# One-core fusion block: biases by DMA instead of GpSimd broadcasts, the channel scales' root first, the second FFN weights made in iteration 0, and a new order table

## The chip, the core and the metric

One core of a Trainium2 chip runs the whole program. The metric is the device time of that core in microseconds (us), from start to end of one execution; lower is better. The engines are PE (TensorE), DVE (VectorE), ACT (ScalarE), POOL (GpSimd) and SP (SyncE, which here only issues DMAs).

## What is computed

For each of 32 images (256 x 256) with 77 text rows of 256:

```
edge  = clip(|x[r,c] - x[r+1,c+1]| + |x[r+1,c] - x[r,c+1]|, 0, 1)      # 256 tokens of 256
h     = concat(edge, txt)                                            # S = 333 tokens, D = 256
h     = h + attention(layernorm(h))       # 16 heads of 16, bias -slope[head] * |i - j|, W_qkv, W_out
g     = layernorm(h)
r     = relu(g @ (tern(w_fc) * scale1).T + gate * (g @ v.T @ fast_b.T @ u.T))    # 1024 hidden
h     = h + (r * r) @ (tern(w_proj) * scale2).T
```

`tern` rounds each weight over its row's mean size to -1, 0 or 1. The ternary weights, the low-rank correction and a scaling of the q and k channels (a square root of a ratio of bounds) are made on the chip, once, from the raw weights.

## The kernel before, in words

**The frame.** Every engine runs the same list of iterations, -1 to 33. `iterations` writes -1, 0 and 1 and the last four out and makes a loop of 2 to 29. Iteration n does parts of several images at once (`parts_of`): "own" (scores and values of image n), "next" (layer norm, qkv of image n + 1), "prev" (projection and FFN of image n - 1), "late" (the end of image n - 2) and "load". Iteration -1 also has the part "weights", and no exp units, but the first four pairs' max units (steps 8 to 15).

**The order.** `ORDER` is a table written out by hand: 16 steps, two for each of 8 pairs of heads. Each step has three score units, 0, 1 and 2, and between them names of general pieces. All compute engines walk through it in its order, each doing its share of a name. In an even step the units are max (slot 0), exp (slot 1), max (slot 2); in an odd one exp (slot 0), max (slot 1), exp (slot 2) (`UNITS`). Max units run four pairs ahead of the exps: PE writes scores to a PSUM slot (L1018), DVE adds the distance bias and takes the row maximum (L819). In an exp unit PE writes scores with the row maximum in (L1018, L1023) and ACT takes the exp (L634). Each slot must be emptied before PE fills it again. So must the two PSUM banks of the general pieces; `BANK_OF` deals the names to them, `fill` waits for `drained`, and whoever evacuates a bank raises it.

**Names that matter here.** `xt` transposes the normalised rows; `qk0` to `qk3` are the q and k products (ACT evacuates them with scale and bias, L596), `*high0` and `*high1` split them into fp16 parts on DVE (L927) and POOL makes the low parts (L542). `v01`, `v2` are the values, `proj0`, `proj1` the projection (DVE, L911, L915), `*split` prepares the row maxima of a group of four heads (DVE, L842, L844), `mt0` to `mt3` transpose them (PE, ACT). `ffn0` to `ffn7` are the hidden rows, relu on ACT (even) and DVE (odd, L920); `*square0` to `*square6` square them on ACT (L671, L672), `*round2`, `*round6` round on DVE (L955) and POOL subtracts for the low half (L512), four times an iteration. `y0` to `y2` need all four.

**SP's queue.** q_aug and k_aug, the operands of the score units, are filled by DMA: `load_aug` issues 12 a group of heads (8 of the high parts, 4 of the low ones), four groups an iteration (L421), and `load_max` two for the row maxima of a group (L428). SP does them in one fixed order: images, maxima of group 1, v_sb, output, group 0, maxima of group 2, h_old, group 1, maxima of group 3, text, group 2, maxima of group 0, group 3. Group 0 waits for `*high0`, and the maxima of group 2 stand behind it. The exp unit of step 8 is the first that reads them.

**Startup.** SP issues the first image and all weights. POOL does image tokens and the first norm's scale, then broadcasts two bias rows and the gate over the partitions (L581, L583), then takes the root (L585). From the root DVE makes qk_scale and the scaled bias; ACT waits for that ahead of its first iteration. Iteration -1 makes the weights: `low_bv`, `low01` to `low67` (low-rank part, PE and DVE), `*scales1`, `*tern0` to `*tern3`, `w1t0` to `w1t3` (first FFN weights), `*wo`, and `*scales2`, `*proj0`, `*proj1`, `scale2`, `w2t0` to `w2t3` (second FFN weights).

Of the kernel before, what the change touches and what calls it, by code (L numbers as in the profile page):

```python
# [16 lines left out]
B, IMG, TXT, D = 32, 256, 77, 256  # L17
S = IMG + TXT
P = 128
# [63 lines left out]
    "xt0 otok3 mt1 ont1 qk1 proj0 qk2 mt2 otok0 x2t0 ffn1 pv1 mt3 otok1 v2 ffn5 ffn7 pv2 otok2 y0 low_bv low01 low23 low45 scale2 w1t3 w2t3".split(),  # L83
    "pv3 y2 xt1 qk0 proj1 pv0 qk3 v01 x2t1 ffn0 ffn2 ffn3 ffn4 ffn6 ont0 mt0 y1 low67 w1t0 w1t1 w1t2 w2t0 w2t1 w2t2".split(),
# [3 lines left out]

def part_of(name):
    return PART_OF[name] if name in PART_OF else PART_OF[name.rstrip("0123456789")]  # L90

# [18 lines left out]
def parts_of(it):  # L110

    if not isinstance(it, int):
        return ("own", "prev", "late", "next", "load")
    here = (("own", 0 <= it < B), ("prev", 1 <= it <= B), ("late", 2 <= it <= B + 1), ("next", it < B - 1),
            ("load", it < B - 2), ("weights", it == -1))
    return tuple(p for p, on in here if on)
# [55 lines left out]
def early_fusion_kernel(nc, x, txt, wqkvT, bqk, q_scale, bv, woT, bo, fast_bT, w_fc, w_proj, uT, v, gate, q_rows,  # L172
                        k_rows, blocks_in, out):
    ctx = ExitStack()
    with ctx:
# [69 lines left out]
        with ExitStack() as scratch:  # L245
# [7 lines left out]
            bias_row = early("bias_row", [1, 2 * D + 1])  # L253
# [28 lines left out]
        ffn_loaded = sem("ffn_loaded")  # L282
        rows_loaded = sem("rows_loaded")
# [4 lines left out]
        rows_ready = sem("rows_ready")  # L288
# [93 lines left out]
        def _(sp):  # L382
# [12 lines left out]
            def load_weights():  # L395
# [12 lines left out]
                sp.dma_start(w2_nat[:, :, :], w_proj.rearrange("(c p) m -> p c m", p=P)).then_inc(ffn_loaded, 16)  # L408
# [3 lines left out]
                sp.dma_start(low_bT, fast_bT).then_inc(ffn_loaded, 16)  # L412

# [76 lines left out]
        def _(pool):  # L490
# [54 lines left out]
            def body(it):  # L545
# [10 lines left out]
                if has("load", it):  # L556
                    sum_edges(it + 2)
# [8 lines left out]
                if has("load", it):  # L566
                    image_tokens(it + 2)
# [12 lines left out]
            pool.wait_ge(qkv_loaded, 16 * 7)  # L580
            pool.partition_broadcast(bias_bc[:, :, :].rearrange("p a d -> p (a d)"), bias_row[:, 0:2 * D],  # L581
# [660 lines left out]
```

## Time and profile before

| what | us |
|---|---|
| median of 3 runs (1754.25 to 1755.96) | 1755.03 |
| the profiled execution's own time | 1753.38 |
| its span in the trace | 1751.6 |

The profile is of one execution. Its span is 1.8 us under that execution's own time and that is 1.65 under the median; differences worked out in the trace are added to the median. Times in rows are from the span's start. In the profile busy PE is modelled from starts and is not PE at its peak, and "issue" as a releaser means that the engine waited for nothing that the profile shows.

### The profile page before, as it was taken

The numbers are of one execution on the slowest core, as the hardware profiler recorded it, in microseconds if no ns is written. First come the engines' busy times: TensorE is split into PE (matmuls) and PEld (weight loads), VectorE is DVE, ScalarE is ACT, GpSimd is POOL, SyncE is SP. The second block draws the span as 40 slices with busy tenths as digits, with TensorE's granted clock in tenths as the row PEclk, the third lists the DMA queues.
The fourth block names the chain that finished last, engine by engine and source line by source line (L and its number), as shares of the span: only waits on it lengthen the run. The fifth ranks groups of instructions, "written<-read, shape, count | busy, mean of one in ns | idle before, by whom it ended". The sixth has DMA issues, their size and how long they took to land.

```text
span 1751.6 us, 53264 instructions
## 1 busy us (share of the span) xinstructions
PE 1599.0 (91%) x15622; PEld 1152.9 (66%) x15622; DVE 1322.9 (76%) x4840; ACT 1115.5 (64%) x2666; POOL 656.8 (37%) x523
## 2 busy tenths in 40 slices
PE   2688999999999999999999999999999999999985
PEld 1446667666666766767676666767666676676654
DVE  3867787778778777877787787788777877877742
ACT  1157666667666666766666667666666666667662
POOL 2223334434433444443334344333434433343222
PEclk9669999999999999999999999999999999999998
DMA  3112222112222121222212112221211222221100
GB/s 108 26 59 63 72 67 61 57 47 67 69 68 68 60 69 35 68 69 69 68 60 67 45 59 69 67 69 59 68 45 59 68 68 69 67 60 58 34 37 16
DMA packets 119746, 105.53 MB, mean 60 GB/s; under 512 B 29848, under 2 KB 110922, under 8 KB 119710
## 3 DMA queue, kind: packets, MB, share of 16 engines
q1 hardware_dynamic: 119710, 105.07, 19.5%
q8 instruction: 20, 0.33, 0.1%
q14 instruction: 16, 0.13, 0.0%
HBM read 22.88 MB, written 10.91 MB: 19 GB/s over the span
## 4 chain that ended last, share of the span: by engine, by line
PE 60%; SPq 14%; DVE 8%; issue 7%; DMA 4%; POOL 3%; ACT 3%; DVEq 0%; POOLq 0%; ACTq 0%
PE bank L1069 36%; SPq L421 13%; PE slot L1018 10%; PE bank L1042 7%; POOL act_T_low L512 3%; DMA q_aug<-max_rows 3%; DVE slot L819 2%; PE bank L1061 2%; PE bank L1079 2%; PE bank L1053 1%; PE slot L1023 1%; SPq L428 1%; DVE h_mid L911 1%; ACT qk L596 1%; DVE qk_parts L927 1%
## 5 line engine op out<-in xcount | busy, mean ns | idle before, releaser
L819 DVE CUSTOM_DVE_ANT_0 slot<-slot,dist 128x333 f32<-128x333 f32 (+1 forms) x1536 | 738.1, 528 | 118.6 <-PE slot L1018 103.6
L634 ACT ACTIVATE probsT<-slot 128x333 f32<-128x333 f32 (+1 forms) x1536 | 578.4, 441 | 141.3 <-PE slot L1023 139.7
L512 POOL TENSOR_TENSOR act_T_low<-relu_T,act_T_high 128x666 fp32r<-128x666 f32 x128 | 206.0, 1609 | 212.2 <-ACT relu_T L672 145.5
L1018 PE MATMUL slot<-q_aug,k_aug 62*128 62x333 f16 (+1 forms) x1536 | 243.8, 314 | 29.9 <-DMA q_aug<-max_rows 26.0
L1042 PE MATMUL bank<-probsT,v_sb 128*32 128x333 f32 (+1 forms) x3072 | 246.6, 454 | 11.5 <-DVE h_mid L915 6.0
L1018 PE MATMUL slot<-k_aug,q_aug 48*128 48x333 f16 (+1 forms) x1536 | 245.6, 316 | 9.1 <-DMA k_aug<-qk_parts 3.5
L819 DVE DVE_READ_ACCUMULATOR2_ANT row_max<- 128x1 f32 (+1 forms) x1536 | 214.1, 139 | 0.0
L1069 PE MATMUL bank<-w2T,act_T_high 128*128 128x256 f32 (+1 forms) x768 | 195.2, 292 | 17.0 <-POOL act_T_low L512 15.7
L1023 PEld LDWEIGHTS slot<-blocks 64*128 64x128 f16 (+1 forms) x3072 | 164.2, 102 | 39.4
L1069 PE MATMUL bank<-w2T,act_T_low 128*128 128x256 f32 (+1 forms) x768 | 186.5, 282 | 0.0
L1069 PE MATMUL bank<-x2T_high,w1T_high 128*128 128x334 f32 x512 | 182.6, 357 | 3.1 <-DVE x2T_low L811 1.3
L549 POOL TENSOR_TENSOR x<-x,h_mid 128x768 f32<-128x768 f32 x32 | 58.0, 1812 | 310.3 <-DVE x L891 310.3
L1023 PE MATMUL slot<-blocks 64*128 64x64 f16 (+2 forms) x3072 | 170.4, 188 | 0.0
L1069 PE MATMUL bank<-x2T_low,w1T_high 128*128 128x334 f32 x512 | 162.6, 318 | 0.0
L1069 PE MATMUL bank<-x2T_high,w1T_low 128*128 128x334 f32 x512 | 162.5, 317 | 0.0
L623 ACT ACTIVATE oT<-bank 128x333 f32<-128x333 f32 x128 | 57.1, 446 | 159.5 <-PE bank L1042 159.5
L1042 PEld LDWEIGHTS bank<-probsT,v_sb 128*32 128x32 f32 (+1 forms) x3072 | 89.3, 111 | 105.3 <-issue 42.1
L1069 PEld LDWEIGHTS bank<-w2T,act_T_high 128*128 128x128 f32 (+1 forms) x768 | 134.5, 175 | 31.0 <-issue 22.5
L1018 PEld LDWEIGHTS slot<-q_aug,k_aug 62*128 62x128 f16 (+1 forms) x1536 | 81.6, 100 | 107.9 <-issue 82.9
L1018 PEld LDWEIGHTS slot<-k_aug,q_aug 48*128 48x128 f16 (+1 forms) x1536 | 81.5, 100 | 100.0 <-issue 82.5
L1069 PEld LDWEIGHTS bank<-w2T,act_T_low 128*128 128x128 f32 (+1 forms) x768 | 134.7, 175 | 0.0
L542 POOL TENSOR_TENSOR qk_parts<-qk,qk_parts 128x666 f16<-128x666 f32 x64 | 93.6, 1462 | 106.0 <-DVE qk_parts L927 106.0
(134 smaller groups left out, 3133.4 us busy)
## 6 DMA issues: line engine op xcount, KB each, us to landing
v_sb<-v_next SPq DMA_DIRECT2D x32, 768.0 KB, 3.7
q_aug<-qk_parts SPq DMA_DIRECT2D x768, 20.8 KB, 1.9
k_aug<-qk_parts SPq DMA_DIRECT2D x768, 20.8 KB, 1.9
h_old<-h_bias SPq DMA_DIRECT2D x32, 384.0 KB, 2.6
imgA<-x_dram SPq DMA_DIRECT2D x32, 256.0 KB, 2.8
out_dram<-x SPq DMA_DIRECT2D x32, 256.0 KB
imgB<-x_dram SPq DMA_DIRECT2D x32, 128.0 KB, 2.5
q_aug<-max_rows SPq DMA_DIRECT2D x256, 2.6 KB
```

The source lines that it names most:

```text
L421: sp.dma_start(aug[row:row + HD, 2 * g:2 * g + 2, :], qk_parts[lo + 32 * a:lo + 32 * a + 32, part, n, :]).then_inc(aug_loaded[g], 16)
L512: pool.tensor_tensor(act_T[1][:, m:m + 2, :], relu_T[:, m:m + 2, :], act_T[0][:, m:m + 2, :].bitcast(F32), ALU.subtract).then_inc(squares_ ...
L542: pool.tensor_tensor(qk_parts[:, 1, two, :], qk[:, two, :], qk_parts[:, 0, two, :], ALU.subtract).then_inc(low_ready, 1)
L549: pool.tensor_tensor(y_sb[:, :, :], y_sb[:, :, :], h_mid[:, :, :], ALU.add).then_inc(y_summed, 1)
L623: act.activation(oT[:, 0:S], bank[k][:, 0:S], ACT.Copy).then_inc(drained[k], 1)
L634: last = act.activation(probsT[0:rows(t), h % RING, t, :], slot[k][0:rows(t), i, 0:S], ACT.Exp, scale=slope(h) / UNIT)
L819: last = dve.tensor_tensor_reduce(slot[k][0:rows(t), i, 0:S], slot[k][0:rows(t), i, 0:S], dist[0:rows(t), (2 - t) * P:(2 - t) * P + S], 1. ...
L1018: last = pe.matmul(slot[k][0:rows(t), a, 0:S], lhs, rhs, start=True, stop=(what == "max"))
L1023: last = pe.matmul(slot[k][0:rows(t), a, first:end], blocks[at, n, 0:rows(t)], blocks[at, 2, 0:end - first], start=False, stop=(n == 1))
L1042: last = pe.matmul(ps[32 * j:32 * j + 32, 0:S], v_sb[0:rows(u), u, h, :], probsT[0:rows(u), h % RING, u, :], start=(u == 0), stop=(u == NT ...
L1061: last = pe.transpose(ps[:, t * P:(t + 1) * P], src[:, t, c * P:(c + 1) * P], ident[:, :])
L1069: last = pe.matmul(dst, lhs(a, c), rhs(b, c), start=(c == 0 and (a, b) == products[0]), stop=(c == n - 1 and (a, b) == products[-1]))
```

## The change

- The two bias rows come as one [128, 512] array from the host and are loaded into every partition by one DMA; the gate comes as [128, 1]. POOL's two broadcasts and their wait go. POOL takes the root as soon as the ratio is there.
- ACT waits for the scaled bias only ahead of evacuating qk in iteration -1. ACT and DVE wait for 3 loads instead of 7 ahead of the qkv weights; PE waits for the score tables only ahead of the first exp unit of iteration 0. The raw w_proj is loaded last, on a semaphore of its own.
- `LATER`: the pieces of the second FFN weights have the part "second", which is iteration 0's.
- ORDER and the banks of some pieces (qk1 and several weight pieces) are dealt out anew; of the pieces of every iteration those at steps 2 to 13 move. POOL sums the edges behind h_bias.

```diff
...
 ORDER = {
     0: [0, "pv3", "xt0", 1, 2, "y2", "mt1"],
-    1: [0, "low_bv", 1, "otok3", "xt1", 2, "*scales1"],
-    2: [0, 1, "ont1", 2, "qk0"],
-    3: [0, 1, "proj0", "*tern0", 2, "*split"],
-    4: [0, 1, "qk1", "*high0", "proj1", "mt2", "*wo", 2, "*norm2"],
-    5: [0, "pv0", 1, 2, "*tern1", "qk2"],
-    6: [0, "qk3", "*tern2", "otok0", 1, "*normalize2", "low01", 2],
-    7: [0, "v01", 1, "*high1", 2, "*split", "x2t0", "x2t1", "*edges"],
-    8: [0, 1, "low23", "low45", 2, "pv1", "ffn0", "mt3"],
-    9: [0, 1, "*tern3", 2, "w1t0", "ffn1"],
-    10: [0, "ffn2", 1, "otok1", 2, "*square0", "ffn3", "low67", "*square2", "*scales2"],
-    11: [0, 1, "v2", "ffn4", "*round2", "*proj0", "ffn5", "*split", 2, "w1t1", "*square4"],
-    12: [0, "scale2", 1, "w1t2", "ffn6", 2, "ffn7", "*square6"],
-    13: [0, "mt0", 1, "*round6", "*proj1", 2, "*norm1", "w2t0", "pv2", "w2t1"],
-    14: [0, 1, 2, "ont0", "y0", "w1t3"],
-    15: [0, 1, "w2t2", 2, "*normalize1", "*split", "w2t3", "y1", "otok2"],
+    1: [0, 1, "otok3", "xt1", 2],
+    2: [0, "low_bv", 1, "ont1", "qk0", 2],
+    3: [0, 1, "*scales1", "proj0", "*split", 2],
+    4: [0, "qk1", "*tern0", "*high0", "*tern2", 1, "mt2", "proj1", 2, "*wo"],
+    5: [0, 1, "*norm2", "*tern1", "pv0", "qk2", 2],
+    6: [0, 1, "qk3", "*normalize2", "low01", 2, "*high1", "low23", "otok0", "v01"],
+    7: [0, 1, "x2t0", "*split", 2, "low45", "x2t1"],
+    8: [0, "*edges", 1, 2, "pv1", "ffn0", "mt3"],
+    9: [0, "w1t0", 1, 2, "ffn1"],
+    10: [0, 1, "ffn2", "*square0", "*tern3", "otok1", 2],
+    11: [0, "ffn3", "*scales2", "*square2", 1, "v2", "ffn4", "*round2", "*proj0", "scale2", "low67", "*split", 2],
+    12: [0, 1, "ffn5", "w1t1", "*square4", "ffn6", "*proj1", 2, "w1t2", "ffn7", "*square6"],
+    13: [0, 1, 2, "mt0", "*round6", "pv2", "*norm1", "w2t0"],
+    14: [0, "w1t3", 1, "w2t1", 2, "ont0", "y0", "w2t2"],
+    15: [0, 1, "*split", "w2t3", 2, "y1", "*normalize1", "otok2"],
 }
...
+LATER = "*scales2 *proj0 *proj1 scale2 w2t0 w2t1 w2t2 w2t3".split()
...
 def part_of(name):
+    if name in LATER:
+        return "second"
+    if name in PREPARE:
+        return "weights"
     return PART_OF[name] if name in PART_OF else PART_OF[name.rstrip("0123456789")]
...
-            ("load", it < B - 2), ("weights", it == -1))
+            ("load", it < B - 2), ("weights", it == -1), ("second", it == 0))
...
-                sp.dma_start(bias_row[:, 0:D], bv).then_inc(qkv_loaded, 16)
-                sp.dma_start(bias_row[:, D:2 * D], bo).then_inc(qkv_loaded, 16)
-                sp.dma_start(bias_row[:, 2 * D:2 * D + 1], gate).then_inc(qkv_loaded, 16)
-                sp.dma_start(wo_raw, woT.rearrange("(c p) n -> p c n", p=P)).then_inc(qkv_loaded, 16)
+                sp.dma_start(bias_bc[:, :, :].rearrange("p a d -> p (a d)"), biases).then_inc(rows_loaded, 16)
...
-                sp.dma_start(w2_nat[:, :, :], w_proj.rearrange("(c p) m -> p c m", p=P)).then_inc(ffn_loaded, 16)
+                sp.dma_start(wo_raw, woT.rearrange("(c p) n -> p c n", p=P)).then_inc(ffn_loaded, 16)
+                sp.dma_start(gate_bc[:, :], gate).then_inc(ffn_loaded, 16)
...
+                sp.dma_start(w2_nat[:, :, :], w_proj.rearrange("(c p) m -> p c m", p=P)).then_inc(proj_loaded, 16)
...
                 if has("prev", it):
                     make_rstd(1, it - 1)
-                if has("load", it):
-                    sum_edges(it + 2)
                 if has("next", it):
                     low_part(nxt, 1)
...
                 if has("load", it):
+                    sum_edges(it + 2)
                     image_tokens(it + 2)
...
-            pool.wait_ge(qkv_loaded, 16 * 7)
-            pool.partition_broadcast(bias_bc[:, :, :].rearrange("p a d -> p (a d)"), bias_row[:, 0:2 * D],
-                                     channels=P).then_inc(rows_ready, 1)
-            pool.partition_broadcast(gate_bc[:, :], bias_row[:, 2 * D:2 * D + 1], channels=P).then_inc(rows_ready, 1)
             pool.wait_ge(bounds_taken, 1)
             pool.tensor_tensor(root[:, :], ratio[:, :], mhalf[:, 0:NC], ALU.pow).then_inc(root_ready, 1)
-            pool.wait_ge(rows_ready, 2)
+            pool.wait_ge(rows_loaded, 16 * 6)
...
             def take_qk(j, it):
 
+                if isinstance(it, int) and it == -1:
+                    act.wait_ge(bias_scaled, 1)
...
-            act.wait_ge(qkv_loaded, 16 * 7)
+            act.wait_ge(qkv_loaded, 16 * 3)
...
-            act.wait_ge(bias_scaled, 1)
             iterations(act, body)
...
-            pe.wait_ge(rows_loaded, 16 * 5)
...
+                if first and what == "exp" and isinstance(it, int) and it == 0:
+                    pe.wait_ge(rows_loaded, 16 * 6)
...
```

## Rows read from the trace of the kernel before

**Rows 1.** The page: busy time by engine; the last chain by line.

```profile
PE 1599.0 (91%) x15622; PEld 1152.9 (66%) x15622; DVE 1322.9 (76%) x4840; ACT 1115.5 (64%) x2666; POOL 656.8 (37%) x523
...
PE bank L1069 36%; SPq L421 13%; PE slot L1018 10%; PE bank L1042 7%; POOL act_T_low L512 3%; DMA q_aug<-max_rows 3%; DVE slot L819 2%; PE bank L1061 2%; PE bank L1079 2%; PE bank L1053 1%; PE slot L1023 1%; SPq L428 1%; DVE h_mid L911 1%; ACT qk L596 1%; DVE qk_parts L927 1%
```

**Rows 2.** Windows by stage: length, busy (PE, PEld, DVE, ACT, POOL), granted clock, DMA.

```profile
21.10:36.10 15.00, 0.01 (x1) 0.00 (x0) 2.07 (x3) 0.49 (x1) 3.81 (x5) 1.00 0.00 0
...
54.00:87.85 33.85, 21.11 (x81) 12.48 (x82) 27.79 (x85) 4.97 (x9) 6.04 (x5) 0.52 0.10 26
87.85:123.20 35.35, 29.72 (x252) 18.42 (x253) 22.17 (x87) 20.91 (x50) 9.96 (x7) 0.69 0.21 65
123.20:133.90 10.70, 9.27 (x87) 4.30 (x85) 8.05 (x35) 6.05 (x17) 1.07 (x2) 0.65 0.14 34
133.90:184.70 50.80, 46.70 (x473) 33.51 (x472) 40.02 (x153) 36.68 (x88) 18.56 (x15) 1.00 0.19 58
829.85:880.63 50.78, 48.56 (x489) 35.13 (x487) 40.14 (x150) 34.54 (x83) 20.37 (x16) 1.00 0.21 62
```

**Rows 3.** Timeline of startup: start, us, engine, line; in brackets idle before and releaser.

```profile
20.23 0.87 PE L1061 MATMUL bank<-ident,xn 128*128 128x128 f32 x3 [3.38 <-ACT xn L677]
24.08 0.80 POOL L581 PARTITION_BROADCAST bias_bc<-bias_row  x1 [5.61 <-issue]
...
32.65 0.73 POOL L585 TENSOR_TENSOR root<-ratio,mhalf 128x2 f32<-128x2 f32 x1 [7.60 <-issue]
...
35.55 0.49 ACT L602 ACTIVATE xT_high<-bank 128x384 fp32r<-128x384 f32 x1 [15.46 <-DVE bqk_sb L757]
...
44.50 0.51 DVE L927 CAST qk_parts<-qk 128x666 f16<-128x666 f32 x1
```

**Rows 4.** Timeline of iteration -1: DVE's work on the second FFN weights.

```profile
66.57 2.28 DVE L761 TENSOR_REDUCE scale<-w_nat 128x2 f32<-128x2048 f32 x1
...
70.85 0.74 DVE L768 TENSOR_SCALAR relu_T<-w_nat,half 128x1024 f32<-128x1024 f32 x1
...
71.63 1.28 DVE L769 SCALAR_TENSOR_TENSOR w_nat<-w_nat,half,relu_T 128x1024 f32<-128x1024 f32 x1
```

**Rows 5.** PE's waits over the whole span: us in total, times, longest.

```profile
PE slot L1018 <- DMA q_aug<-max_rows: 26.0, 30, 1.1
...
PE bank L1069 <- POOL act_T_low L512: 15.7, 30, 4.0
```

**Rows 6.** SP's queue in the loop, steps 4 to 8.

```profile
860.62 2.54 SPq L421 DMA_DIRECT2D q_aug<-qk_parts  x4
...
868.46 1.31 SPq L428 DMA_DIRECT2D q_aug<-max_rows  x2
```

**Rows 7.** Timeline of step 4 in the loop: PE, ACT and DVE.

```profile
858.00 0.42 PE L1069 MATMUL bank<-xT_high,wqkv_high 128*128 128x334 f32 x1
...
859.24 0.63 ACT L596 ACTIVATE qk<-bank,bqk_sb,qk_scale 128x333 f32<-128x333 f32 x1 [0.21 <-PE bank L1069]
...
859.50 0.14 DVE L819 DVE_READ_ACCUMULATOR2_ANT row_max<- 128x1 f32 x1
860.01 0.51 DVE L927 CAST qk_parts<-qk 128x666 f16<-128x666 f32 x1 [0.37 <-ACT qk L596]
```

**Rows 8.** Timeline of steps 12 to 14 in the loop, around the fourth subtraction and y0.

```profile
835.21 1.60 POOL L512 TENSOR_TENSOR act_T_low<-relu_T,act_T_high 128x666 fp32r<-128x666 f32 x1 [1.55 <-ACT relu_T L672]
...
836.86 0.51 DVE L819 CUSTOM_DVE_ANT_0 slot<-slot,dist 77x333 f32<-77x333 f32 x1 [0.45 <-PE slot L1018]
...
838.43 1.60 POOL L512 TENSOR_TENSOR act_T_low<-relu_T,act_T_high 128x666 fp32r<-128x666 f32 x1 [1.62 <-DVE act_T_high L955]
...
840.32 0.38 PE L1069 MATMUL bank<-w2T,act_T_high 128*128 128x256 f32 x1 [0.41 <-POOL act_T_low L512]
```

**Rows 9.** Timeline of PE: the same piece, pv, in iteration 0 and in the loop.

```profile
127.29 3.52 PE L1042 MATMUL bank<-probsT,v_sb 128*32 128x333 f32 x24
...
860.91 1.89 PE L1042 MATMUL bank<-probsT,v_sb 128*32 128x333 f32 x24 [0.22 <-DVE h_mid L915]
```

More of the change, by code:

```diff
@@ L82, with made_in @@
 BANK_OF = {name: k for k, names in enumerate((
-    "xt0 otok3 mt1 ont1 qk1 proj0 qk2 mt2 otok0 x2t0 ffn1 pv1 mt3 otok1 v2 ffn5 ffn7 pv2 otok2 y0 low_bv low01 low23 low45 scale2 w1t3 w2t3".split(),
-    "pv3 y2 xt1 qk0 proj1 pv0 qk3 v01 x2t1 ffn0 ffn2 ffn3 ffn4 ffn6 ont0 mt0 y1 low67 w1t0 w1t1 w1t2 w2t0 w2t1 w2t2".split(),
+    "xt0 otok3 mt1 ont1 proj0 qk2 mt2 otok0 x2t0 ffn1 pv1 mt3 otok1 v2 ffn5 ffn7 pv2 otok2 y0 low_bv low45 w1t0 w1t1 w1t3 w2t1 w2t2".split(),
+    "pv3 y2 xt1 qk0 qk1 proj1 pv0 qk3 v01 x2t1 ffn0 ffn2 ffn3 ffn4 ffn6 ont0 mt0 y1 low01 low23 low67 w1t2 scale2 w2t0 w2t3".split(),
 )) for name in names}
 PART_OF.update(low_bv="weights", low="weights", w1t="weights", scale="weights", w2t="weights")
+LATER = "*scales2 *proj0 *proj1 scale2 w2t0 w2t1 w2t2 w2t3".split()
 def part_of(name):
+    if name in LATER:
+        return "second"
+    if name in PREPARE:
+        return "weights"
     return PART_OF[name] if name in PART_OF else PART_OF[name.rstrip("0123456789")]
+def made_in(name):
+    return 0 if name in LATER else -1
 def kind_of(name):
@@ L169, in slot_uses_max, with early_fusion_kernel @@
     return slot_uses(n - 1, p + PAIRS - LEAD, second) if p < LEAD else slot_uses(n, p - LEAD, second)
-def early_fusion_kernel(nc, x, txt, wqkvT, bqk, q_scale, bv, woT, bo, fast_bT, w_fc, w_proj, uT, v, gate, q_rows,
+def early_fusion_kernel(nc, x, txt, wqkvT, bqk, q_scale, biases, woT, fast_bT, w_fc, w_proj, uT, v, gate, q_rows,
                         k_rows, blocks_in, out):
@@ L252, in early_fusion_kernel @@
             low_bv = early("low_bv", [RANK, D])
-            bias_row = early("bias_row", [1, 2 * D + 1])
         act_T = pair("act_T", [P, NM, S])
@@ L282, in early_fusion_kernel @@
         ffn_loaded = sem("ffn_loaded")
+        proj_loaded = sem("proj_loaded")
         rows_loaded = sem("rows_loaded")
@@ L287, in early_fusion_kernel @@
         tables_ready = sem("tables_ready")
-        rows_ready = sem("rows_ready")
         dve_step = sem("dve_step")
@@ L774, in prepare @@
                 if name == "*scales1":
-                    dve.wait_ge(ffn_loaded, 16 * 6)
+                    dve.wait_ge(ffn_loaded, 16 * 7)
                     ternary_scale(w1_nat[:, :, :], D, scale1, half1)
                 if name == "*scales2":
+                    dve.wait_ge(proj_loaded, 16)
                     ternary_scale(w2_nat[:, :, :], HID, scale2, half2)
@@ L788, in prepare, with take_low_rank @@
                 if name == "*wo":
+                    dve.wait_ge(ffn_loaded, 16 * 7)
                     step(split(wo, wo_raw, everything))
-            def take_low_rank(name):
-                take_wait(dve, name, -1)
+            def take_low_rank(name, it):
+                take_wait(dve, name, it)
                 m = int(name[3])
@@ L852, in take_v @@
                 else:
-                    dve.wait_ge(rows_ready, 2)
+                    dve.wait_ge(rows_loaded, 16 * 6)
                 take(name, it, lambda ps: dve.tensor_tensor(
@@ L876, in take_general @@
                 if name == "low_bv":
-                    dve.wait_ge(rows_ready, 2)
+                    dve.wait_ge(ffn_loaded, 16 * 7)
                     take(name, it, lambda ps: dve.tensor_scalar(low_bv[:, :], ps[0:RANK, 0:D], gate_bc[0:RANK, :], None,
@@ L880, in take_general @@
                 if kind.startswith("low") and n:
-                    take_low_rank(name)
+                    take_low_rank(name, it)
                 if kind == "w1t":
@@ L941, in body @@
                             split_maxima(got[0], got[1] // 2)
-                        elif name in PREPARE and has("weights", it):
+                        elif name in PREPARE and has(part_of(name), it):
                             prepare(name)
@@ L964, in _ @@
             layer_norm(0, h_new, 0)
-            dve.wait_ge(qkv_loaded, 16 * 7)
+            dve.wait_ge(qkv_loaded, 16 * 3)
             step(split(wqkv, wqkv_raw, everything))
@@ L1100, in general @@
                 if name == "low_bv":
-                    pe.wait_ge(ffn_loaded, 16 * 6)
+                    pe.wait_ge(ffn_loaded, 16 * 7)
                     fill(name, it, lambda ps: pe.matmul(ps[0:RANK, 0:D], low_bT, low_v, start=True, stop=True))
@@ L1104, in general @@
                     if n == 1:
-                        step_taken(pe, "low_bv", it)
+                        step_taken(pe, "low_bv", made_in("low_bv"))
                     fill(name, it, lambda ps: low_rank(ps, n - 1))
@@ L1111, in general @@
                     for m in (4 * (n % 2), 4 * (n % 2) + 2):
-                        step_taken(pe, f"low{m}{m + 1}", it)
+                        step_taken(pe, f"low{m}{m + 1}", made_in(f"low{m}{m + 1}"))
                     fill(name, it, lambda ps: transpose_four(
@@ L1222 @@
                                    for j in range(NC)] for p in range(P)], np.float32),
-        "bv_dram": np.ascontiguousarray(a["L0_attn_b_qkv"][2 * D:].reshape(1, D)),
+        "biases_dram": np.tile(np.concatenate([a["L0_attn_b_qkv"][2 * D:], a["L0_attn_b_out"]]), (P, 1)),
         "woT_dram": np.ascontiguousarray(a["L0_attn_W_out"].T),
-        "bo_dram": np.ascontiguousarray(a["L0_attn_b_out"].reshape(1, D)),
         "fast_bT_dram": np.ascontiguousarray(a["L0_ffn_fast_b"].T),
@@ L1230 @@
         "v_dram": a["L0_ffn_v"],
-        "gate_dram": np.ascontiguousarray(a["L0_ffn_gate"].reshape(1, 1)),
+        "gate_dram": np.full((P, 1), a["L0_ffn_gate"], np.float32),
         "q_rows_dram": q_rows.view(np.uint16),
```

## The prediction, made before the changed kernel was run

> **What bounds the kernel.** I read the busy times, the chain that ended last, the windows by stage, then the waits and timelines of the stages that the diff touches. The page shows PE busy for 91% of the span [rows 1]; the reader should not stop there. In the loop one iteration takes 50.78 us and PE is busy for 48.56 of it [rows 2], so a new order can win at most 2.2 us an iteration. The chain by line then shows SP's queue (L421) with 13% and the DMA of the row maxima with 3% [rows 1]: PE is not the only bound. The waits say where. In 30 iterations PE waits for the row maxima, 26.0 us together or 0.87 each, and 30 times for POOL's act_T_low, about 0.4 each once one of 4.0 is left out [rows 5]. So the loop is a ring: PE works from the exp unit of step 8 through to step 4 of the next iteration, there `*high0` releases SP, SP issues group 0's twelve DMAs from 860.62 and only at 868.46 the maxima behind them [rows 6], and for those the exp unit of step 8 waits. What PE waits for between step 4 and step 8 costs nothing as long as that ring is the bound; y0's wait, in the other part of the ring, costs in full.
>
> Startup is another matter. From 21.10 to 36.10 PE is busy for 0.01 us and nobody else for over 4 [rows 2]: everything waits for the root. PE had the first transposes done at 21.1, and ACT evacuates them at 35.55 only, after 15.46 us of idle time [rows 3]. POOL shows two gaps with nothing to wait for, 5.61 ahead of the broadcasts and 7.60 ahead of the root [rows 3]. In the stretch from 54.00 to 87.85 DVE is the bound, busy for 27.79 of 33.85 us [rows 2].
>
> **Startup, part by part.** *Root and broadcasts.* Without the broadcasts the root loses both gaps and their own 1 us, some 14 us, and comes at about 20 instead of 32.65. Moreover the transposes' evacuation no longer waits for it: 35.55 becomes 21.1, 14.4 earlier. The second pair of transposes now stands ahead of `low_bv` on PE and not behind it, about 1.2 us more (an estimate: one small product and its wait for the bank). In front of `*high0` DVE gets `*scales1` and one pair of ternary pieces, as before. So `*high0` moves from 44.50 [rows 3] to about 29, 15.6 earlier. The gaps go because they stand only around the broadcast in this trace; the bound from the other side, a root that keeps its 7.60, is a rival below. The GPSIMD Engine Reference of the Trainium skill, section Instruction dispatch, puts the first call to a freshly loaded kernel at some 6 us with no visible instruction. The 5.61 agrees; for the 7.60 on the way back the row stands alone, and by the page's figure alone the root would gain some 7 us and not 14.
>
> *The moved waits.* ACT's wait for the scaled bias now stands ahead of qk's evacuation, with exps and everything else of ACT queued behind it, but qk's first product ends at some 25 us and the bias is there by 22: nothing, while the root keeps that lead. POOL's and PE's waits for the tables: nothing; both need them after 20 us. The bias array is 256 times the bytes of a bias row and stands ahead of the tables in SP's queue: 0 to 1 us on loads that are not awaited before 20, so 0; if that cover is gone, up to 1. w_proj comes last on the queue and is first used in iteration 0: nothing.
>
> *To the first max unit.* SP needs 7.8 us for group 0 [rows 6] and would let PE start at about 38. But `low23`, the values and `low45` now stand ahead of that unit on PE, two of them on one bank behind DVE: some 5 us more, about 43.5, against 54.0 before. That is 10.5 earlier of the 15.6.
>
> *The DVE-bound stretch.* It loses `*scales2` (2.28 and, with the small scalings and copies, about 3.5) and two halves of 0.74 + 1.28 [rows 4], 7.5 together, and the two low pieces done ahead, 1.8. Of its 6 us of DVE idle time I take 2.5 away, since the w2 transposes held the banks. 33.85 becomes 22. Iteration 0 thus starts 10.5 + 11.8 = 22 us earlier. No DMA is added there.
>
> *Iteration 0.* The same 7.5 of DVE lands in its steps 11 to 15, where DVE was busy for 8.05 of 10.70 us [rows 2]. The 2.65 idle takes 2.3 of it: 5.2 later. ACT's four w2 copies and PE's transposes lie beside it. SP's group 2 waits for the exp of step 11 and slips with it, and so do the maxima of group 0 and group 3 queued behind, all needed an iteration later. Startup in sum: -22 + 5 = -17. Bounds: -22 if iteration 0 hides all of it, -8 if PE's clock or new bank waits take half.
>
> **The loop, part by part.** *Step 4.* qk1 now stands ahead of the exp unit and on the other bank, so it starts some 0.4 before 858.00 and ACT ends its copy at about 859.45 instead of 859.87. DVE's maxima end at 859.64 [rows 7], so `*high0` can follow them at 859.6 instead of 860.01: 0.4 earlier, and with it SP and the maxima behind. That is the ring, so it counts: 0.4.
>
> *y0.* The max unit of step 13 now goes ahead of mt0. DVE idled 0.45 for that unit [rows 8]; its maxima, and the rounding queued behind them, come some 0.4 earlier, POOL starts its fourth subtraction before 838.43 and y0's 0.41 [rows 8] shrinks, to nothing at best. Against this `ffn5` and `*square4` come later, so the third subtraction moves towards the fourth. I take half, 0.2; bounds 0 and 0.4.
>
> *The rest.* `v01`, now close behind qk3 on one bank, waits about 0.3 for ACT's copy; x2t and pv0 wait a little less. All that lies in step 4 to 8, in the shadow of SP's queue. POOL's edge sum behind h_bias lets the second low half go earlier; group 2's DMAs, its reader, wait for step 11 anyway: nothing. norm2 a unit later: ACT reaches `*normalize2` later still: nothing.
>
> So 0.6 an iteration, with bounds of 0 (a new wait outside the shadow eats it) and 0.9. Over the 29 iterations from 2 to 30 that is -17.
>
> **Sum.** -17 - 17 = -34 on the profiled execution's own 1753.4, that is 1719; its span lies 1.8 under that, and the median 1.65 above it. Against the median of 1755.0: 1721.
>
> **Rivals.** *Startup alone.* The hand-overs I walked through in steps 9 to 13 have margins of some 0.2 us; one that fails costs as much as the ring gains. For it: PE is nearly full (48.56 of 50.78). Against it: the two waits named are the two longest. -17 gives 1738.
>
> *PE at half its clock into iteration 1.* The granted clock is 0.52, 0.69 and 0.65 in the three stretches from 54.00 to 133.90, where PE has many short gaps, and 1.00 after that [rows 2]. pv takes 3.52 us at the lower level, 1.2 GHz, and 1.89 at 2.4 [rows 9]. If the longer DVE-bound end of iteration 0 keeps PE low over the first 20 us of iteration 1, of which about 17 are PE's, that costs up to 10: -17 + 10 - 17 = -24, 1731. Against it: before, the same steps already had gaps and the clock came back. TensorE: Matmul & The Clock Gate of the Trainium skill, Part 1, calls the slow level the default that activity releases; by that rule sparser steps speak against this change, and the trace's three stretches agree.
>
> *The root keeps its gap* (the change does not do what it says): the root at about 28, qk's evacuation 3 us late, -31, 1724. For it: nothing is shown that the 7.60 waits for. Against it: POOL's earlier power had no such gap.
>
> *Slower: y0 starved.* `*square4` waits on ACT for `ffn5`'s relu, which DVE now does behind `*split` and the max unit of step 12. Each subtraction of POOL takes 1.60 [rows 8]; PE wants y0 at 839.91. The third started at 835.21; by my walk it comes at about 835.8. Up to 836.4 the fourth is not moved; from there y0 waits one for one in every iteration. Startup's 17 and step 4's 0.4 are used up when that wait grows by about 1 us over today's 0.41, so the point is a third subtraction at about 837.9 or later. At 838.5 y0 would wait 1.6 more: -17 + 29 x (1.6 - 0.4) = +18, 1773. For it: ACT's queue is strict, and exps stand ahead of the squares. Against it: 2 us of margin.
>
> **How the numbers follow.** Forecast 0.50, startup alone 0.23, clock 0.12, root 0.07, slower 0.08. The predicted time is the forecast's, 1721. Its own bounds: startup -22 with 0.9 an iteration gives 1707; the range's upper end is startup -12 with no gain in the loop, 1743. Left out are the slower case, the low startup bound with an unchanged loop, and a better loop than I can see. 0.2% is 3.5 us, about what a measurement of this kernel can tell from no change: all cases but the last lie well below that; with a little for a mixture that ends near zero, faster 0.89, same 0.03, slower 0.08.
>
> **What would show it.** In the changed profile: no POOL gap between the first norm's scale and the root, root near 20; the first qk split near 29; first max unit near 43, iteration 0's near 66; a DVE-bound end of iteration 0 some 5 us longer; a period near 50.2 with the wait for the maxima at step 8 still there (about 0.7) and y0's at 0.2 or less. A period of 50.8 or more, a first max unit after 50, or a wait in steps 9 to 15 that is not there now would make the prediction wrong.

## The result, and the profile after

The changed kernel takes 1723.62 us (median of 4 runs, 1723.17 to 1724.66), the kernel before 1755.01 in the same comparison (1754.25 to 1755.96): a ratio of 0.982 with a 95% interval of 0.9805 to 0.9839, 31.4 us less. The forecast was 1721, in a range of 1707 to 1743. The profiled execution's span is 1721.4 us, before 1751.6.

The page of the changed kernel, the lines that answer to [rows 1]: busy time by engine, then the chain by line.

```profile
PE 1597.3 (93%) x15622; PEld 1146.4 (67%) x15622; DVE 1353.2 (79%) x4840; ACT 1106.5 (64%) x2666; POOL 657.6 (38%) x521
...
PE bank L1079 30%; SPq L432 12%; PE slot L1028 9%; PE bank L1052 7%; DVE slot L828 6%; POOL act_T_low L523 3%; DMA q_aug<-max_rows 3%; PE bank L1071 2%; DVE row_max L828 2%; DVE act_T_high L964 1%; PE bank L1089 1%; PE slot L1033 1%; SPq L439 1%; PE bank L1063 1%; DVE relu_T L929 1%
```

PE does the same work (1597.3 us) in a shorter span. One busy time rose: DVE has 1353.2 us with the same 4840 instructions, 30 more than before. Something on DVE got slower, and the page alone does not say what.

Startup, the timeline that answers to [rows 3]:

```profile
19.65 0.70 POOL L591 TENSOR_TENSOR root<-ratio,mhalf 128x2 f32<-128x2 f32 x1 [1.41 <-DVE ratio L760]
...
20.91 1.13 ACT L608 ACTIVATE xT_high<-bank 128x384 fp32r<-128x384 f32 x2 [1.06 <-PE bank L1071]
...
28.86 0.51 DVE L936 CAST qk_parts<-qk 128x666 f16<-128x666 f32 x1 [0.57 <-ACT qk L602]
...
44.00 0.74 PE L1028 MATMUL slot<-k_aug,q_aug 48*128 48x333 f16 x4
```

The root comes at 19.65 and waits for nothing but its own input; both gaps of POOL are gone. The evacuation of the transposes is at 20.91 (before 35.55), `*high0` at 28.86 (44.50), the first max unit at 44.00 (54.0).

Marks in the rest of startup and in the loop: SP's issue of `v_sb<-v_next`, which comes once an iteration. First the kernel before, iterations 0, 1 and 31:

```profile
94.11 0.56 SPq L441 DMA_DIRECT2D v_sb<-v_next  x1
145.11 0.55 SPq L441 DMA_DIRECT2D v_sb<-v_next  x1
...
1665.65 0.54 SPq L441 DMA_DIRECT2D v_sb<-v_next  x1
```

Then the changed kernel, the same three:

```profile
72.09 0.56 SPq L452 DMA_DIRECT2D v_sb<-v_next  x1
127.78 0.55 SPq L452 DMA_DIRECT2D v_sb<-v_next  x1
...
1634.14 0.54 SPq L452 DMA_DIRECT2D v_sb<-v_next  x1
```

The changed kernel is 22.0 us earlier at the mark in iteration 0, 17.3 in iteration 1, 31.5 in iteration 31. So startup is worth 17.3 us and the loop another 14.2 over 30 iterations; behind the last mark 1.3 are lost again, as the spans differ by 30.2. In the middle of the loop an iteration takes 50.36 us instead of 50.78.

This mark stands some 10 us inside an iteration. An iteration begins on PE with a max unit, in the kernel before at 87.85 and at 133.92, the edges of two windows of [rows 2]. In the changed kernel these units of iterations 0 and 1 are:

```profile
61.72 0.46 PE L1028 MATMUL slot<-k_aug,q_aug 48*128 48x333 f16 x2 [0.88 <-DVE row_max L828]
...
116.87 0.32 PE L1028 MATMUL slot<-k_aug,q_aug 48*128 48x333 f16 x2
```

Iteration 0 thus begins 26.1 us earlier and takes 55.2 instead of 46.1, 9.1 longer; iteration 1 begins 17.1 earlier.

PE's waits over the whole span, which answer to [rows 5] (us in total, times, longest):

```profile
PE bank L1079 <- POOL act_T_low L523: 19.7, 32, 4.0
PE slot L1028 <- DMA q_aug<-max_rows: 14.2, 30, 0.8
...
PE bank L1079 <- DVE relu_T L929: 10.9, 32, 0.7
```

The wait for the maxima at step 8 halved (26.0 to 14.2). The one for POOL's act_T_low, which the change was to shorten, grew from 15.7 to 19.7. A third one, for DVE's relu_T, had 1.0 in 2 and is new as a wait of every iteration: it stands ahead of `ffn7`, which takes the PSUM bank that `ffn5` leaves. To see what that nets to, I cut one iteration of the loop in three: from the exp unit of step 8 to the first unit of step 4, from there to `*high0`, and from `*high0` through SP's queue to step 8 again. Windows of the kernel before: length, PE busy, granted clock, DMA.

```profile
820.37:857.15 36.78, 36.06 (x358) 1.00 0.19 53
857.15:860.01 2.86, 2.74 (x29) 1.00 0.89 332
860.01:871.15 11.14, 9.76 (x104) 1.00 0.10 24
```

The same three of the changed kernel:

```profile
796.41:833.20 36.79, 35.62 (x360) 1.00 0.18 55
833.20:835.66 2.46, 2.29 (x25) 1.00 0.96 354
835.66:846.77 11.11, 10.62 (x105) 1.00 0.10 24
```

The third stretch is SP's queue and takes 11.1 us in both; PE works more of it, since `proj1` now runs there (from 835.57; before from 859.04, in the second stretch) and pv0's wait of 0.22 [rows 9] is gone. That changes nothing: the wait for the maxima at its end falls from 0.87 to 0.45, and the stretch is no shorter. The second is step 4: 2.86 became 2.46, exactly the 0.4 of the forecast. The first holds y0, and here the forecast's other 0.2 is missing: 36.78 became 36.79.

Where it went is seen in steps 11 to 14. The timeline of the changed kernel there, POOL, DVE, ACT and PE:

```profile
858.10 1.62 POOL L523 TENSOR_TENSOR act_T_low<-relu_T,act_T_high 128x666 fp32r<-128x666 f32 x1 [0.66 <-DVE act_T_high L964]
858.15 1.59 DVE L853 SCALAR_TENSOR_TENSOR max_parts<-row_max,max_parts 128x12 f16<-128x12 f32 x1
...
860.55 0.49 DVE L929 TENSOR_SCALAR relu_T<-bank 128x333 f32<-128x333 f32 x1
...
861.10 0.42 PE L1079 MATMUL bank<-x2T_high,w1T_high 128*128 128x334 f32 x1 [0.32 <-DVE relu_T L929]
861.17 0.76 ACT L679 ACTIVATE act_T_high<-relu_T 128x666 fp32r<-128x666 f32 x1 [1.52 <-DVE relu_T L929]
...
862.75 1.61 POOL L523 TENSOR_TENSOR act_T_low<-relu_T,act_T_high 128x666 fp32r<-128x666 f32 x1 [3.03 <-ACT relu_T L680]
...
864.91 1.59 POOL L523 TENSOR_TENSOR act_T_low<-relu_T,act_T_high 128x666 fp32r<-128x666 f32 x1 [0.55 <-DVE act_T_high L964]
...
866.78 0.38 PE L1079 MATMUL bank<-w2T,act_T_high 128*128 128x256 f32 x1 [0.52 <-POOL act_T_low L523]
```

Read it from the top. The second instruction of step 11's `*split` writes 12 columns; it starts 0.05 us after POOL's second subtraction and ends with it, after 1.59 us. Behind it on DVE stand a max unit and `ffn5`'s relu, which is done at 861.04 only. PE waits 0.32 for it ahead of `ffn7`, ACT 1.52 ahead of `*square4`; POOL's third subtraction starts at 862.75, the fourth at 864.91, and y0 waits 0.52, where it waited 0.41 [rows 8]. The third does not hold the fourth, as POOL stands idle 0.55 between them: the fourth waits for DVE's `*round6`, and that needs `*square6`, which ACT does behind `*square4`. `*round6` starts at 864.08, 0.28 before the third subtraction ends, and itself takes 0.66, where it took 0.50 in the kernel before. In the middle of the loop (300 to 1500) the group of these instructions reads, in all, with the mean in ns:

```profile
L853 DVE SCALAR_TENSOR_TENSOR max_parts<-row_max,max_parts 128x12 f16<-128x12 f32 x95 | 50.4, 531 | 14.0
```

One of four collides: 3 at 0.17 and one at 1.6 make the mean of 531 ns. Before, the same group had 16.1 us in 94, a mean of 171 ns. The 34.3 us more in 24 iterations are 1.4 each. Over the whole span the group has 66.3 us instead of 23.9. Against that the first instruction of the split, which in the kernel before took 328 ns in the mean and up to 650, fell from 40.3 us to 24.0. Together that is 26 of DVE's 30 us. So the kernel before had such a collision too: there the first instruction of step 11's split starts at 833.06, takes 0.63 and ends with POOL's second subtraction (832.06, 1.60 long).

### The profile page after: what moved, and what is told of

Read it like the earlier page. It is cut to its first block, busy times and chain, and to the rows that moved or that the text cites. A ratio compares the mean times of both kernels' runs of the same rounds, so it can differ in the third digit from the quotient of the medians.

```text
span 1721.4 us, 53261 instructions
## 1 busy us (share of the span) xinstructions
PE 1597.3 (93%) x15622; PEld 1146.4 (67%) x15622; DVE 1353.2 (79%) x4840; ACT 1106.5 (64%) x2666; POOL 657.6 (38%) x521
## 4 chain that ended last, share of the span: by engine, by line
PE 52%; DVE 15%; SPq 14%; issue 9%; POOL 4%; DMA 3%; ACT 2%; DVEq 1%; POOLq 0%; ACTq 0%
PE bank L1079 30%; SPq L432 12%; PE slot L1028 9%; PE bank L1052 7%; DVE slot L828 6%; POOL act_T_low L523 3%; DMA q_aug<-max_rows 3%; PE bank L1071 2%; DVE row_max L828 2%; DVE act_T_high L964 1%; PE bank L1089 1%; PE slot L1033 1%; SPq L439 1%; PE bank L1063 1%; DVE relu_T L929 1%
## 5 line engine op out<-in xcount | busy, mean ns | idle before, releaser
L1028 PE MATMUL slot<-q_aug,k_aug 62*128 62x333 f16 (+1 forms) x1536 | 245.0, 315 | 20.9 <-DMA q_aug<-max_rows 14.2
L1079 PE MATMUL bank<-w2T,act_T_high 128*128 128x256 f32 (+1 forms) x768 | 196.2, 293 | 20.9 <-POOL act_T_low L523 19.7
L1052 PEld LDWEIGHTS bank<-probsT,v_sb 128*32 128x32 f32 (+1 forms) x3072 | 90.2, 110 | 96.7 <-issue 34.3
```

Of the source, the lines that this page charges most:

```text
L1028: last = pe.matmul(slot[k][0:rows(t), a, 0:S], lhs, rhs, start=True, stop=(what == "max"))
L1052: last = pe.matmul(ps[32 * j:32 * j + 32, 0:S], v_sb[0:rows(u), u, h, :], probsT[0:rows(u), h % RING, u, :], start=(u == 0), stop=(u == NT ...
L1079: last = pe.matmul(dst, lhs(a, c), rhs(b, c), start=(c == 0 and (a, b) == products[0]), stop=(c == n - 1 and (a, b) == products[-1]))
```

## The experiments

My theory after reading the trace: startup does what was forecast; the loop has SP's queue and y0's chain as two places in one sequence, each of which costs in full; step 4 gave 0.4, and y0's chain lost to the split what the new order gained. The rivals are named with each run. Each kernel is the changed one with the edit shown, and each comparison ran beside the kernel before (medians of 1752.5 to 1755.3).

**e1, the split ahead of the rounding.** DVE's order in step 11, nothing else:

```
-    11: [..., "ffn4", "*round2", "*proj0", "scale2", "low67", "*split", 2],
+    11: [..., "ffn4", "*split", "*round2", "*proj0", "scale2", "low67", 2],
```

The split now comes while POOL stands still, since its second subtraction waits for `*round2`.

> The changed kernel, with the split of step 11 ahead of the rounding and not behind it. Theory 'blocked split': in the changed loop the second operation of this split takes 1.59 us instead of 0.17 because POOL's second subtraction (858.10 to 859.72) runs beside it; that holds ffn5's relu, then ffn6 (0.32 of PE idle time) and the squares, and so keeps y0's wait at 0.5. Ahead of the rounding the split should take 0.2 to 0.4, ffn6's wait should go, y0's shrink to 0.3 or less, and the period fall from 50.36 by 0.3 to 0.6: 9 to 17 us less, 1707 to 1715. Rival 'ring alone': SP's queue sets the period whatever DVE does in steps 11 to 13, PE's time won there comes back as a longer wait at step 8, and the time stays within 3 us of 1723.6. Rival 'rounding late': the rounding behind the split delays POOL's second subtraction by what was won, no change.

Measured: 1700.76 us, ratio 0.969 (0.9676 to 0.9708), 22.9 less than the changed kernel. Timeline of e1, the second instruction of the split between two of POOL's subtractions:

```profile
797.84 0.17 DVE L853 SCALAR_TENSOR_TENSOR max_parts<-row_max,max_parts 128x12 f16<-128x12 f32 x1
...
798.74 1.63 POOL L523 TENSOR_TENSOR act_T_low<-relu_T,act_T_high 128x666 fp32r<-128x666 f32 x1 [1.20 <-DVE act_T_high L964]
```

The three windows of e1, cut as above:

```profile
786.86:822.88 36.02, 35.48 (x360) 1.00 0.19 56
822.88:825.34 2.46, 2.29 (x25) 1.00 0.96 356
825.34:836.46 11.12, 10.62 (x106) 1.00 0.10 25
```

The time is under the 1707 to 1715 that were expected. All of the gain is in the stretch that holds y0: 36.79 became 36.02, while the other two stand still. POOL even starts its second subtraction later than in the changed kernel (by its idle time, 1.20 instead of 0.66), and still the iteration is 0.77 us shorter. The wait ahead of `ffn7`, which the expectation calls ffn6, is gone and y0's is 0.23.

**e8 and e9, what the split waits for.** Both keep the order of the changed kernel. e8 makes the second instruction a tensor_scalar with one SBUF input:

```
-                dve.scalar_tensor_tensor(out=parts[:, :, :, 1, :], in0=row, scalar=1.0 / MAX_UNIT,
-                                         in1=parts[:, :, :, 0, :], op0=ALU.mult, op1=ALU.subtract)...
+                dve.tensor_scalar(parts[:, :, :, 1, :], row, 0.0, None, ALU.mult)...
```

> The changed kernel with the second instruction of the split of the row maxima (two SBUF inputs) made a tensor_scalar with one SBUF input at the same place, behind the same semaphore, which writes zeros: the maxima's low parts are left out. If the 1.59 us of that instruction come from its two SBUF inputs while GpSimd's subtraction runs, it takes 0.2 here, the waits ahead of ffn6 and y0 go as in e1, and the time is 1699 to 1706. The rival, that any instruction at that place waits until GpSimd ends (the semaphore, or the port as such): it takes 1.4 to 1.6 here too, and the time is 1721 to 1726.

Measured: 1723.24 us. The first theory of this run fell: with one input it waits as well. Timeline of e8, DVE's instruction and POOL's subtraction:

```profile
857.26 1.61 POOL L523 TENSOR_TENSOR act_T_low<-relu_T,act_T_high 128x666 fp32r<-128x666 f32 x1 [0.66 <-DVE act_T_high L963]
857.31 1.60 DVE L853 TENSOR_SCALAR max_parts<-row_max 128x12 f16<-128x12 f32 x1
```

```
+                low = max_parts[:, k, :, :].rearrange("p t (a c h) -> p (t a) c h", a=2, c=2)
+                dve.tensor_reduce(low[:, :, 1, :], zeros[:, :, :, :], AX.X, ALU.max)...
```

> The changed kernel with the second instruction of the split made a tensor_reduce over twelve single elements, which reads one small SBUF tensor of zeros and writes the same twelve columns at the same place, behind the same semaphore: the maxima's low parts are left out. 
Measured: 1697.87 us, ratio 0.969 (0.9668 to 0.9706), 1.1 under the range that was expected. Timeline of e9:

```profile
843.24 1.63 POOL L524 TENSOR_TENSOR act_T_low<-relu_T,act_T_high 128x666 fp32r<-128x666 f32 x1 [0.67 <-DVE act_T_high L966]
843.29 0.17 DVE L856 TENSOR_REDUCE max_parts<-zeros 128x12 f16<-128x12 f32 x1
```

Same place, same semaphore, 0.05 us into the subtraction as before, and it takes 0.17. So it is the kind of instruction; that e9 also reads another tensor, of zeros, was not tested by itself. The wait ahead of `ffn7` is gone and y0's is 0.23 as in e1, and an iteration takes 49.6 us, without any change of order. The 2.9 us under e1 lie in iteration 0, which by SP's marks takes 52.5 in e9 and 55.9 in e1. SBUF — State Buffer of the Trainium skill, section Who interferes with whom, says that one pair of SBUF ports is locked by GpSimd or by VectorE for a whole instruction; VectorE asks for it with two SBUF inputs, or with a copy, cast or tensor_scalar from SBUF to SBUF in a two-port mode, and never for a tensor_reduce on trn2. The three runs agree with this in turn, 1.59, 1.60 and 0.17 us; no row shows whether e8's tensor_scalar ran in a two-port mode.

**e10, e7 and e2, the queue of SP.** In e10 the two DMAs of step 8's row maxima are issued by ACT, right behind the copy that makes them, and not by SP behind group 0's DMAs; e7 is the same on top of e1:

```
                     take_maxima(name, it, n)
+                    if n == 2:
+                        step_taken(act, "mt2", it)
+                        for a in range(2):
+                            act.dma_start(q_aug[HALF * a + KLIN:HALF * a + KMAX, 4:6, :],
+                                          max_rows[4 * a:4 * a + 4, 0, :]).then_inc(max_loaded[2], 16)
...
-                    load_max("mt2", 2, it)
```

> The changed kernel with its own order (split where it was) and the DMAs of step 8's row maxima issued from ScalarE's queue as in e7. From e1 to e7 that was worth 10.0 us. If the wait of step 8 and that of y0 are two places of one sequence that both cost in full, the 0.45 at step 8 goes and the period falls by 0.3: 1711 to 1716. The rival, that y0's chain is the bound and takes up what step 8 gives back: y0's and ffn6's waits grow from 0.84 together to over 1.1 and the time stays within 3 us of the changed kernel's, 1721 to 1726.

> Built on e1 (the split moved ahead of the rounding, 1700.8). The two DMAs of step 8's row maxima are issued from ScalarE's queue right behind the evacuation that makes them, and no longer stand in SyncE's queue behind group 0's DMAs. If SyncE's queue is what the 0.45 us wait of step 8 hangs on, that wait goes (under 0.1) and the period falls by 0.25 to 0.45: 1687 to 1694. The rival, that the issue holds ScalarE for some 1.2 us while exps are due behind it: TensorE waits for emptied slots instead and the time is within 4 us of e1's or above it.

Measured: e10 1711.63 us (0.977, 0.9747 to 0.9792), 12.0 less than the changed kernel; e7 1690.72 us (0.9636, 0.962 to 0.9652), 10.0 less than e1. Not all of that is the loop's: by SP's marks iteration 0 takes 53.2 us in e10 and 55.7 in the changed kernel, 52.8 in e7 and 55.9 in e1, and e8 with the changed kernel's loop has 54.2. No run says why, so 2 or 3 us of iteration 0 are no finding. In the middle of the loop an iteration is 0.31 shorter in e10 than in the changed kernel and in e7 than in e1. PE's waits of e10 from 300 to 1500:

```profile
PE bank L1083 <- POOL act_T_low L522: 12.6, 24, 0.6
PE bank L1083 <- DVE relu_T L933: 7.8, 24, 0.3
PE bank L1075 <- DVE o_norm L881: 5.1, 24, 0.2
PE bank L1083 <- ACT qk L601: 4.1, 24, 0.2
```

The same of e7:

```profile
PE bank L1083 <- POOL act_T_low L522: 5.7, 25, 0.2
PE bank L1075 <- DVE o_norm L881: 5.1, 24, 0.2
PE bank L1083 <- ACT qk L601: 4.1, 24, 0.2
```

The maxima are in neither list. In e10 the waits of y0 (12.6 in 24 iterations) and `ffn7` (7.8) are those of the changed kernel in the same window, 12.6 and 7.8: they did not grow to take up what step 8 gave back, so the two places do add up. e7 has an iteration of 49.29 us with PE busy for 48.43 of it, and is the fastest kernel of this study, 3.6% below the one before.

e2 left the maxima on SP's queue and moved them ahead of group 0's low parts:

```
                         load_aug(0, part)
+                        if part == 0 and has("own", it):
+                            load_max("mt2", 2, it)
```

> The changed kernel, with SP issuing the maxima of group 2 behind group 0's eight high-part DMAs and ahead of its four low-part ones, 2.5 us earlier. Theory 'ring': the exp unit of step 8 waits for these maxima, 0.45 us an iteration in the changed loop, and the period is what SP's queue makes it; then this wait goes, nothing else on PE needs the low parts before step 8's end, and the period falls by 0.3 to 0.45, that is 9 to 13 us, to 1711 to 1715. Rival 'PE full anyway': the wait at step 8 only collects what would else be waited for at pv1 or ffn0 behind x2T's low part; the wait moves there and the time stays within 3 us of 1723.6.

Measured: 1745.84 us (0.994), 22.2 more than the changed kernel: a miss. Timeline of e2, SP's queue and the next unit of PE:

```profile
802.34 1.32 SPq L439 DMA_DIRECT2D q_aug<-max_rows  x2
803.78 1.22 SPq L432 DMA_DIRECT2D q_aug<-qk_parts  x2
805.04 1.23 SPq L432 DMA_DIRECT2D k_aug<-qk_parts  x2
...
807.96 0.32 PE L1031 MATMUL slot<-k_aug,q_aug 48*128 48x333 f16 x2 [1.06 <-DMA k_aug<-qk_parts]
```

The maxima were issued earlier, but a max unit reads group 0's low parts, stands on PE ahead of the exp unit that reads the maxima, and now waits 1.06 us for those parts, which come later by the maxima's 1.3 and more. My expectation had said that nothing else was waiting for them. What counts is the last of SP's 14 DMAs, whichever it is; swapping them does not help, taking two off the queue does.

**e4, e5 and e6, startup.** e4 has the changed startup (biases by DMA, the root first, the waits as moved) with the order table and the banks of the kernel before, and all weights in iteration -1:

```
-ORDER = {...}, BANK_OF = {...}, LATER = "*scales2 *proj0 *proj1 scale2 w2t0 w2t1 w2t2 w2t3".split()
+ORDER = {...}, BANK_OF = {...} of the kernel before, LATER = []
```

> The kernel before with the biases by DMA, the root first and the later waits, but the old order table and all weights in iteration -1. Theory: both gaps of POOL go with the broadcasts, the root comes near 20 instead of 32.65 and the first transposes leave PSUM near 21 instead of 35.55; the loop keeps its period of 50.78 and its waits: 13 to 15 us less than before, 1740 to 1742. Rival 'the root keeps its gap': the 7.60 us stand, the bias comes near 30 and 3 to 8 us are won, 1747 to 1752. Rival 'DVE-bound stretch takes it back': under 8 us won though the root is early.

Measured: 1741.55 us, 13.7 less than the kernel before beside it (1755.25), and a period of 50.76: without the new order the loop is that of before. Its mark in iteration 1 is at 131.8, 13.3 earlier than before. So of the 17.3 us of startup 13 are the root's and the moved waits', and 4 need the new order with the later weights.

e5 adds one broadcast back, of a constant into a tile that nobody reads, ahead of the root:

```
+            pool.partition_broadcast(spare[:, :], mhalf[0:1, 0:1], channels=P)
             pool.wait_ge(bounds_taken, 1)
```

> The changed kernel with one broadcast of a single number put back ahead of the root; nothing reads it. Theory: the gaps of 5.6 ahead of a broadcast and 7.6 behind it belong to the switch of POOL's work and not to the bytes, so both return, the root goes from 19.65 to about 32, DVE waits for it, and startup loses 10 to 12 us: 1733 to 1736. Rival 'only the wait for the loads': the gaps came from waiting for bias rows; a broadcast of a number that is on the chip costs under 1 us, 1724.

Measured: 1736.64 us, 13.0 more, just above the range that was expected. POOL's timeline in e5:

```profile
17.58 1.02 POOL L515 TENSOR_TENSOR shift<-neg_mean,rstd 128x3 f32<-128x3 f32 x1
24.32 0.28 POOL L591 PARTITION_BROADCAST spare<-mhalf  x1 [5.72 <-issue]
31.90 0.73 POOL L593 TENSOR_TENSOR root<-ratio,mhalf 128x2 f32<-128x2 f32 x1 [7.29 <-issue]
```

Both gaps are back around an instruction of 0.28 us, and the root is at 31.90, near the 32.65 of before.

e6 puts all weight steps back into iteration -1, in the new order:

```
-LATER = "*scales2 *proj0 *proj1 scale2 w2t0 w2t1 w2t2 w2t3".split()
+LATER = []
```

> The changed kernel with all weight steps in iteration -1 again (nothing left for iteration 0). The prediction's term: two scales2/proj steps and the w2t evacuations, some 5 us of VectorE's and ScalarE's work, were moved behind the start of iteration 0 and cost less there than in front: so +4 to +6, about 1728. The rival, that they cost the same on either side because VectorE is the bound of both stretches: within 1.5 of the changed kernel, 1722 to 1725.

Measured: 1729.14 us, 5.5 more. The marks of e6, iterations 0 and 1:

```profile
84.60 0.56 SPq L452 DMA_DIRECT2D v_sb<-v_next  x1
132.72 0.55 SPq L452 DMA_DIRECT2D v_sb<-v_next  x1
```

By these marks e6 is 12.5 us later than the changed kernel, and wins back 7.6 by the next. By the max units that begin iterations 0 and 1 (77.83 and 121.94 in e6) it is 16.1 later and wins back 11.0. So moving the second FFN weights is worth 16.1 in front of iteration 0 and costs 11.0 in it. The new order without it gives 0.9 less than e4 by the mark in iteration 1 (132.72 against 131.8).

## Why the prediction was right, and where it was not

**Root and broadcasts: right.** The root at 19.65 (about 20), `*high0` at 28.86 (29), the first max unit at 44.00 (43.5). e5 shows that the gaps belong to the broadcast and that one of them is enough for both: the 7.6 on the way back was the broadcast's as well. The rival that the root keeps its gap is ruled out.

**Startup in sum: right, by luck in its parts.** Forecast were -22 up to iteration 0, with its first unit near 66, and +5 in it, -17 together. Measured are -26.1 (61.72) and +9.1, -17.1 together: both terms were too small by 4, and the errors cancel. The DVE-bound stretch fell from 33.85 to 17.7 us and not to 22. e6, where that stretch is 33.8 again, shows that the second FFN weights alone are worth 16.1 there, where the prediction had 7.5 of DVE's work and 2.5 of its idle time. In iteration 0 they cost 11.0, more than the whole 7.5, so nothing shows that idle time hid 2.3 of them. What e6 does confirm is the direction: the work costs more in front of iteration 0 than in it, by 5. That the SP marks read -22.0 and then +4.7 is no confirmation, as they stand inside the iteration.

**Step 4: right.** The stretch from step 4's first unit to `*high0` went from 2.86 to 2.46, the forecast 0.4, and `*high0` follows DVE's maxima as the text had it, which end at 835.69 in the iteration that was cut. That SP's queue is the ring behind it is shown by e7 and e10: with two DMAs off it, the wait at step 8 is gone and the iteration 0.31 us shorter in both.

**y0: wrong.** Forecast was 0.2 less, half of what the earlier max unit of step 13 seemed to give; the stretch did not get shorter at all, and y0's wait grew from 0.41 to 0.52. The text saw that `ffn5` and `*square4` come later. It counted the split ahead of them at its usual duration, and did not look at what POOL does at that moment. It takes 1.4 more, and e1 shows what that is worth: with the collision gone the stretch is 0.77 shorter, and y0's wait is 0.23, which is the forecast's 0.2 less than before. The rest of what e1's stretch is under that of before, some 0.6, is in PE's busy time there (36.06 to 35.48), and no run takes it apart. The step that failed is thus this term, mis-sized: 0 instead of 0.2 an iteration. Of the signs that the prediction named, two say so: y0's wait was to be 0.2 or less, and a wait in steps 9 to 15 that was not there before was to make it wrong; `ffn7`'s 0.32 is one. The loop gave 14.2 in all and not 17. That 1723.6 is so near to 1721 owes something to the cancelling terms of startup.

**The rivals.** *Startup alone* is ruled out by the loop's 14.2; e4, which is near to it, takes 1741.55 where 1738 was given, as it lacks the 4 us that the order is worth in startup. *Slower, y0 starved* named the very chain (third subtraction behind `*square4` behind `ffn5`'s relu) and a point from which it decides: 836.4 on the clock of before. The third subtraction came 4.03 us ahead of y0 in the changed kernel and 5.11 before, so on that clock at some 836.4: at the point, not past it. What brought it there was a mechanism that the prediction did not have, and what y0 then waited for was `*round6` behind `*square6`, not the third subtraction itself. *PE at half its clock*: the lower level, 1.2 GHz, did hold longer late in iteration 0, from 87.8 to 111.7 where it had held from 120.4 to 130.7. Windows of the changed kernel; the order is PE, PEld, DVE, ACT, POOL, clock, DMA:

```profile
87.80:111.70 23.90, 16.50 (x126) 8.78 (x117) 17.27 (x56) 7.53 (x20) 6.03 (x5) 0.50 0.11 27
111.70:127.78 16.08, 14.45 (x151) 9.37 (x149) 12.41 (x46) 12.83 (x31) 0.00 (x0) 1.00 0.17 49
```

But it ended there: from 111.70 on, before iteration 1 begins, PE has 2.4 GHz. In these 23.9 us neither PE (16.50) nor DVE (17.27) is full; DVE's busy time in the whole of iteration 0 rose from 30.2 to 41.6 us, and the mean granted clock there is 0.70, before 0.68 and in e6 0.81. How much of the 9.1 that iteration 0 got longer is the clock's and how much DVE's added work stays open, and no run was made to part them.

What moved into steps 4 to 8 behind `*high0` was worthless there, as the forecast had said of all that lies in the shadow of SP's queue: PE is busy for 0.86 us more of SP's 11.1 us, and the stretch has the same length. The order table also moves `*split` and `*normalize1` in step 15, which the list of the change leaves out; no run takes that apart.

## What to carry to other kernels

Cut an iteration at the two or three hand-overs that form its ring, and compare the lengths of the pieces between two kernels: that separates a step that gained 0.4 from one that gained nothing, where the sum of the waits mixes them. When an order by hand is dealt out anew, look at every small VectorE instruction from SBUF to SBUF and at what GpSimd runs at that moment: 12 columns can take as long as GpSimd's whole subtraction, and moving them one place forward was worth more here (22.9 us) than the order's own gain in the loop (14.2). Another kind of instruction at the same place was not held (e9, which leaves the low parts of the maxima out, so it is no replacement as it stands). When terms of a startup are added up, measure each one where it was forecast: here two were off by 4 us each way and the sum hid it. In this queue what PE waited for was the last of the DMAs, so taking two off it helped and swapping them did not.

## What was not expected of the hardware

- A VectorE instruction of 0.17 us held until GpSimd's subtraction ended, 1.59 us, with two SBUF inputs (the changed kernel) and 1.60 with one (e8), while a reduction at the same place took 0.17 (e9).
- One broadcast of 0.28 us costs 13 us on GpSimd: 5.72 ahead of it and 7.29 behind it, ahead of an ordinary tensor_tensor (e5). The second gap is the longer one.
- Two DMA issues less on SP's queue, some 1.3 us of it, shortened the iteration by 0.31 (e7, e10): the 0.45 us wait at step 8 was all that they could give.
